# Attention with 64x32 tiles, groups of three, and value sums in two banks

**Profile.** One profiled execution on the slowest core, in us unless ns is written; L12 is line 12 of the kernel. 1 busy time (PEld: TensorE's weight loads), 2 busy tenths in 40 slices (PEclk: granted clock), 3 DMA queues, 4 the chain that ended last, 5 costly groups with the idle time before them and its releaser, 6 DMA issues.

```text
span 3004.3 us, 53203 instructions
## 1 busy us (share of the span) xinstructions
PE 2819.5 (94%) x21844; PEld 955.0 (32%) x21844; DVE 805.6 (27%) x1182; ACT 2574.9 (86%) x2422; POOL 779.8 (26%) x1421
## 2 busy tenths in 40 slices
PE   7989999999998999999989999999999999999997
PEld 3442222222222222222222222222222222355554
DVE  5751111111122324111222332111323232134411
ACT  4669999999998999999989999999989999844553
POOL 2123222222223233222233332223323223200000
PEclk9989999999999999999999999999999999999999
DMA  5540000000100000011010000101000001121010
GB/s 144 167 146 21 29 28 26 26 26 29 37 26 29 31 26 26 26 47 37 26 31 29 27 26 24 44 31 38 28 18 29 23 24 44 52 87 33 17 33 19
DMA packets 65626, 120.92 MB, mean 40 GB/s; under 512 B 10034, under 2 KB 55180, under 8 KB 63892
## 3 DMA queue, kind: packets, MB, share of 16 engines
q1 hardware_dynamic: 63324, 110.93, 11.7%
q0 software_dynamic: 2048, 6.43, 0.6%
HBM read 67.30 MB, written 51.30 MB: 39 GB/s over the span
## 4 chain that ended last, share of the span: by engine, by line
PE 43%; ACT 34%; issue 16%; DMA 4%; DVE 1%; SPq 1%; POOL 0%; ACTq 0%; POOLq 0%
ACT shared L824 34%; PE ps L738 16%; PE ps L664 6%; PE ps L707 6%; PE ps L715 6%; PE ps L661 5%; PE ps L691 3%; DMA halves<-att_rows 2%; DMA k_halves<-halves 1%; PE ps L607 1%; DVE std L939 0%; PE ps L601 0%; PE ps L622 0%; DMA band_rows<-band_sb 0%; SPq L455 0%
## 5 line engine op out<-in xcount | busy, mean ns | idle before, releaser
L824 ACT ACTIVATE shared<-ps 128x1572 f32<-128x1572 f32 (+1 forms) x1857 | 2256.3, 1322 | 140.4 <-PE ps L661 61.3
L738 PE MATMUL ps<-shared,va 128*32 128x393 f32 x12800 | 1448.2, 528 | 0.2 <-DVE flag_i L971 0.2
L900 POOL TENSOR_TENSOR shared<-shared,e_all 128x310 f32<-128x310 f32 (+19 forms) x1344 | 722.2, 550 | 1691.4 <-ACT shared L824 1686.2
L664 PE MATMUL ps<-qa,ka 48*128 48x393 f16 (+12 forms) x3808 | 634.2, 320 | 52.6 <-ACT shared L824 49.9
L661 PE MATMUL ps<-qa,ka 51*128 51x393 f16 (+18 forms) x3360 | 573.1, 316 | 59.1 <-ACT shared L824 54.7
L738 PEld LDWEIGHTS ps<-shared,va 128*32 128x32 f32 x12800 | 360.5, 149 | 499.4 <-issue 406.8
L664 PEld LDWEIGHTS ps<-qa,ka 48*128 48x128 f16 x3808 | 185.6, 95 | 585.9 <-ACT shared L824 437.2
L661 PEld LDWEIGHTS ps<-qa,ka 51*128 51x128 f16 (+1 forms) x3360 | 155.5, 95 | 619.0 <-ACT shared L824 518.0
L977 DVE COPY xc<-ps 128x393 f32<-128x393 f32 x64 | 36.4, 569 | 1168.3 <-PE ps L738 1168.3
L842 ACT ACTIVATE qa<-ps,b 128x393 f32<-128x393 f32 x256 | 136.5, 586 | 82.6 <-PE ps L707 82.6
L982 DVE RECIPROCAL sq<-sq 128x393 f32<-128x393 f32 x64 | 167.4, 2615 | 2.2
(11 more groups left out here) (137 smaller groups left out, 1344.1 us busy)
## 6 DMA issues: line engine op xcount, KB each, us to landing
qa<-q_halves SPq DMA_DIRECT2D x64, 196.5 KB
ka<-k_halves SPq DMA_DIRECT2D x64, 196.5 KB
att_rows<-std SPq DMA_DIRECT2D x64, 196.5 KB, 2.6
v_rows<-v_sb SPq DMA_DIRECT2D x4, 1600.0 KB, 6.7
va<-v_rows SPq DMA_DIRECT2D x32, 200.0 KB, 16.0
ln_rows<-ln SPq DMA_DIRECT2D x32, 196.5 KB, 5.4
q_halves<-halves SPq DMA_DIRECT2D x32, 196.5 KB, 3.0
k_halves<-halves SPq DMA_DIRECT2D x32, 196.5 KB, 3.9
```

Of the source, the lines that this page charges most:

```text
L664: last = nc.tensor.matmul(out[:, cut:W], ka[r:r + 48, par, k0:k0 + keys], qa[r:r + 48, par, q0 + cut:q0 + W], start=True, stop=True, tile_ ...
L738: last = nc.tensor.matmul(ps[quad:quad + 32, O_PS, 0:W], va[0:keys, par, :, kt], pr[0:keys, g % SLOTS_PR, j], start=(kt == 0), stop=(kt == ...
L824: nc.scalar.activation(pr[:, g % SLOTS_PR, 0:m], ps[:, b0:b0 + m, 0:W], ACT.Exp, scale=1.0 / (LIFT * LIFT)).then_inc(s_exp, 1)
L900: nc.gpsimd.tensor_tensor(p, p, e_all[0:keys, n % HEADS, t:t + z - a], ALU.mult).then_inc(s_biased, 1)
```

**Timings so far.**

| what | value |
|---|---|
| time, median of 3 runs (lowest to highest) | 3004.4 us (3003.92 to 3008.26) |
| the profiled execution: its time, its span | 3005.91 us, 3004.3 us |
| TensorE matmuls busy | 2819.5 us (94%) |
| ScalarE busy | 2574.9 us (86%) |
| VectorE busy, GpSimd busy | 805.6 us, 779.8 us |
| value matmuls (L738): busy, instructions | 1448.2 us, 12800 |
| score matmuls (L661, L664): busy | 573.1 us and 634.2 us |
| share of the chain that ended last | PE 43%, ACT 34%, issue 16% |
| granted TensorE clock, mean | 0.977 of full speed |

**Computes.**

```python
h = tokens(x)                                    # B=4, T=3137 rows, 128 features
def attention(z):                                # HEADS=8, HEAD_DIM=16
    q, k, v = heads(z @ Wq), heads(z @ Wk), heads(z @ Wv)
    attn = softmax(q @ k.T * HEAD_DIM ** -0.5 + bias_table[bucket(key - query)])
    return merge(attn @ v) @ Wo
h = h + attention(layernorm(h))
h = h + experts(layernorm(h))                    # pooled gate, top 2 of 8 experts, 128->512->128, GELU
```

**Modification.** Groups have 3 units each (2 with a guest, which takes the third bank), and the ring has 10 slots of 3 instead of 8 of 4. A score tile of up to 48 or 51 rows by 128 keys is split in matmuls of 32 keys each, and the row half (0 or 64) alternates from unit to unit across groups. The value product of 128 keys is split in two of 64 keys, the lower half summed in bank 6 and the upper in bank 7; the lower sums have semaphores of their own, and VectorE copies the lower bank and then adds the upper one. A turn of TensorE takes at most one batch, and none where a guest stands, unless a batch has come to a lag of HOLD groups. Rows 65 to 127 of the last key tile's values are set to zero, since the halves are now always 64 rows.

```diff
@@ -27,8 +27,9 @@
 REACH = 91
 HALF_BITS = 0x3FFFFFFF
 ROOT = 2.0 ** 62 * 1.355
-GMAX = 4
-SLOTS_PR = 8
+GMAX = 3
+SLOTS_PR = 10
+HOLD = 6
 BATCHES = 100
 BAND = P + 2 * REACH
 PAIRS = 96
@@ -101,8 +102,8 @@
         places += [(q + 1 + i // 3) * PASS + (35, 58, 80)[i % 3] for i in range(4 * CH)] + [(q + 14) * PASS + 58]
     groups, guest_at, u = [], {}, 0
     while u < len(units):
-        size = GMAX - len(groups) % 2
-        if size == GMAX and len(guest_at) < len(places) and u >= places[len(guest_at)]:
+        size = GMAX
+        if len(guest_at) < len(places) and u >= places[len(guest_at)]:
             guest_at[len(groups)] = len(guest_at)
             size = GMAX - 1
         groups.append(list(range(u, min(u + size, len(units)))))
@@ -178,7 +179,7 @@
         with ctx:
             shared = sbuf(ctx, "shared", [P, B * TP])
             xt = shared[0:50].rearrange("p (b t) -> p b t", b=B)
-            pr = shared[:].rearrange("p (g j w) -> p g j w", g=SLOTS_PR, j=GMAX)
+            pr = shared[:, 0:SLOTS_PR * GMAX * W].rearrange("p (g j w) -> p g j w", g=SLOTS_PR, j=GMAX)
             w_emb = sbuf(ctx, "w_emb", [50, P])
             wq = sbuf(ctx, "wq", [P, P])
             wk = sbuf(ctx, "wk", [P, P])
@@ -327,6 +328,8 @@
             s_biased = semaphore(held, "f_band")
             s_pv = primed(held, "f_pv", BATCHES)
             s_o = primed(held, "f_o")
+            s_o_low = semaphore(held, "f_o_low")
+            s_pv_low = semaphore(held, "f_pv_low")
             s_shuf = semaphore(held, "f_shuf")
             s_inv = semaphore(held, "f_inv")
             s_norm_o = semaphore(held, "f_norm_o")
@@ -364,7 +367,7 @@
             spare += [s_wc, s_hsel, s_n2, s_n2k, s_h, s_xc, s_h_mm, s_xc_mm, s_sq, s_var, s_std, s_rstd, s_ln, s_qk_mm, s_qk_sq, s_hi, s_lo,
                       s_norm_mm, s_norm, s_v_mm, s_v, s_band_mm, s_right, s_shift, s_band, s_hid, s_hid_mm, s_eo, s_eo_mm]
 
-            GUEST_PS, LATE_PS, HID_PS, EO_PS = 3, 6, 0, 4
+            LATE_PS, HID_PS, EO_PS = 6, 0, 4
             GUESTS = 4 * CH + 1
             EW = 16 * 8
             NU = 2 * CH
@@ -387,7 +390,7 @@
             LATE_MAX, LATE_EXP, LATE_POOL, LATE_GATE, LATE_GEXP, LATE_PICK = 36, 36, 37, 39, 39, 40
             LATE[LATE_GATE] = B * GUESTS - 1
 
-            O_PS = 7
+            O_PS = 6
             NLD = 10
             AHEAD = 2
             DELAY = 2
@@ -655,14 +658,16 @@
                         keys = min(P, T - kt * P)
                         k0, q0 = kt * P, c * W
                         cut = min(max(k0 - REACH - q0, 0), W)
-                        r = 64 * (j % 2)
+                        r = 64 * (u % 2)
                         out = ps[0:keys, GMAX * (g % 2) + j]
-                        if cut > 0:
-                            last = nc.tensor.matmul(out[:, 0:cut], ka[r:r + 51, par, k0:k0 + keys], qa[r:r + 51, par, q0:q0 + cut],
-                                                    start=True, stop=True, tile_position=(r, 0))
-                        if cut < W:
-                            last = nc.tensor.matmul(out[:, cut:W], ka[r:r + 48, par, k0:k0 + keys], qa[r:r + 48, par, q0 + cut:q0 + W],
-                                                    start=True, stop=True, tile_position=(r, 0))
+                        for x in range(0, keys, 32):
+                            y = min(x + 32, keys)
+                            if cut > 0:
+                                last = nc.tensor.matmul(out[x:y, 0:cut], ka[r:r + 51, par, k0 + x:k0 + y], qa[r:r + 51, par, q0:q0 + cut],
+                                                        start=True, stop=True, tile_position=(r, x))
+                            if cut < W:
+                                last = nc.tensor.matmul(out[x:y, cut:W], ka[r:r + 48, par, k0 + x:k0 + y], qa[r:r + 48, par, q0 + cut:q0 + W],
+                                                        start=True, stop=True, tile_position=(r, x))
                     last.then_inc(s_score, 1)
 
                 def visit(k, bank):
@@ -729,28 +734,42 @@
                         pe.wait_ge(s_chain, 8)
                     if kt == 0:
                         pe.wait_ge(s_vld[par], (n // 2 + 1) * 16)
-                        pe.wait_ge(s_o, at(m // KT))
-                    for u in batches[m]:
-                        n, kt, c = units[u]
-                        keys = min(P, T - kt * P)
-                        quad = 32 * (c % 4)
-                        g, j = place(u)
-                        last = nc.tensor.matmul(ps[quad:quad + 32, O_PS, 0:W], va[0:keys, par, :, kt], pr[0:keys, g % SLOTS_PR, j],
-                                                start=(kt == 0), stop=(kt == KT - 1), tile_position=(0, quad))
+                    for half in range(2):
+                        r = 64 * half
+                        if kt == 0 and m > 0:
+                            if half == 0:
+                                pe.wait_ge(s_o_low, m // KT)
+                            else:
+                                pe.wait_ge(s_o, at(m // KT))
+                        for u in batches[m]:
+                            n, kt, c = units[u]
+                            quad = 32 * (c % 4)
+                            g, j = place(u)
+                            last = nc.tensor.matmul(ps[quad:quad + 32, O_PS + half, 0:W], va[r:r + 64, par, :, kt], pr[r:r + 64, g % SLOTS_PR, j],
+                                                    start=(kt == 0), stop=(kt == KT - 1), tile_position=(r, quad))
+                        if half == 0 and kt == KT - 1:
+                            last.then_inc(s_pv_low, 1)
                     last.then_inc(s_pv, 1)
 
                 done = 0
-                for g in range(NG + DELAY + 2):
+                for g in range(NG + DELAY + AHEAD):
                     if g < NG:
                         scores(g)
+                    turn = 1
                     if g in guest_at:
-                        visit(guest_at[g], GUEST_PS)
-                    while done < NB and group_of[batches[done][-1]] + (done % KT == 0) <= g - DELAY - AHEAD:
+                        visit(guest_at[g], GMAX * (g % 2) + 2)
+                        turn = 0
+                    while done < NB:
+                        lag = g - group_of[batches[done][-1]] - (done % KT == 0)
+                        if lag < DELAY + AHEAD or (turn == 0 and lag < HOLD):
+                            break
                         values(done)
                         done += 1
+                        turn = 0
                 while done < NB:
                     values(done)
                     done += 1
+                pe.wait_ge(s_o, at(2 * NBH))
                 pe.wait_ge(s_exp, NG)
                 pe.wait_ge(s_guest, (B - 1) * GUESTS)
                 for U in range(B * NU + 1):
@@ -867,8 +886,14 @@
                 nc.gpsimd.memset(ka[32:64].bitcast(F32), lift_pair).then_inc(s_init, 1)
                 nc.gpsimd.memset(ka[96:128].bitcast(F32), lift_pair).then_inc(s_init, 1)
                 pool.wait_ge(s_init, 2)
-                nc.gpsimd.memset(va[:, :, HD:32], 1.0).then_inc(s_init, 1)
+                nc.gpsimd.memset(va[:, :, HD:32, 0:KT - 1], 1.0).then_inc(s_init, 1)
                 pool.wait_ge(s_init, 3)
+                nc.gpsimd.memset(va[64:P, :, HD:32, KT - 1], 0.0).then_inc(s_init, 1)
+                pool.wait_ge(s_init, 4)
+                nc.gpsimd.memset(va[0:64, :, HD:32, KT - 1], 1.0).then_inc(s_init, 1)
+                pool.wait_ge(s_init, 5)
+                nc.gpsimd.memset(va[64:LAST, :, HD:32, KT - 1], 1.0).then_inc(s_init, 1)
+                pool.wait_ge(s_init, 6)
 
                 def step(b, s):
                     n0 = b * CH
@@ -973,8 +998,11 @@
                 def drain(q):
 
                     side = q % 2
+                    dve.wait_ge(s_pv_low, q + 1)
+                    nc.vector.tensor_copy(o_sb[:, side], ps[:, O_PS, 0:W]).then_inc(s_o_low, 1)
+                    dve.wait_ge(s_o_low, q + 1)
                     dve.wait_ge(s_pv, BATCHES + KT * (q + 1))
-                    nc.vector.tensor_copy(o_sb[:, side], ps[:, O_PS, 0:W]).then_inc(s_o, 1)
+                    nc.vector.tensor_tensor(o_sb[:, side], ps[:, O_PS + 1, 0:W], o_sb[:, side], ALU.add).then_inc(s_o, 1)
                     dve.wait_ge(s_o, at(q + 1))
                     nc.vector.tensor_copy(tick[:, 0:1], o_sb[:, side, 0:1]).then_inc(s_tick, 1)
                     nc.vector.stream_shuffle(inv[:, side], o_sb[:, side], [HD + i % HD for i in range(32)]).then_inc(s_shuf, 1)
@@ -1082,7 +1110,7 @@
                 dve.wait_ge(s_set3, 2)
                 for g in range(NG + 4):
                     if g in guest_at:
-                        receive(guest_at[g], GUEST_PS)
+                        receive(guest_at[g], GMAX * (g % 2) + 2)
                     if g in drain_at:
                         drain(drain_at[g])
                     if g in max_at:
```

(2 more changed lines are left out.)

**Effect.** Run time went down by 3.9%.

| | median, us | runs | ratio to the kernel before |
|---|---|---|---|
| before | 3006.33 | 4 | |
| after | 2889.38 | 4 | 0.9611, 95% interval 0.9592 to 0.9629 |

The change is 117 us faster. From the page of the kernel after: busy time of TensorE, what the last chain was made of, and the costliest groups (busy, mean ns of one, idle before).

A forecast was written before the change was run, and what follows sets the result against it. ScalarE's exponentials were taken to set the 2404 us attention stage, 2256.3 us busy and 140.4 us idle. 3004 + 29 for smaller groups - 100 of idle time = 2933, stated as 2935 us; range 2895 to 3030 us.

The forecast's parts named there:

- Idle time before ScalarE's exponentials, 100 us to go: Attention stage: about 100 of the 140 us that ScalarE stands idle before exponentials should go, leaving 40.
- Where it stood: ScalarE's idle time was put mostly at 64 pass ends, with two batches in a row at TensorE's lower clock.
- The price of smaller groups, 29 us more: ScalarE in attention: 2166 exponentials in place of 1857, at 1.07 us for three in a row, 29 us more.
- The slack of TensorE, 0.74 us of work per group: TensorE in attention: a score round and a half plus 0.75 of a batch make 0.74 us per 1.07 us.
- switching "should cost less": TensorE in attention: one tile shape for scores and values should make switching between them cheaper; no size given.
- The lower clock in the steady state: TensorE, idle a third of each period, drops its clock: 220 us more, some 3150 us; slower overall had 0.23.

**Why the prediction was wrong.**

The main cause: scores and values have one tile shape, so TensorE no longer loses 0.27 us at the two changes of shape in a turn with a batch; over 1600 batches that is 432 us of its time, by an estimate. Where TensorE sets the pace, a turn with a batch takes 0.99 us, and with either half of the reshaping undone 1.27 to 1.29 us; undoing either one costs 209 or 207 us. With that slack ScalarE sets the pace, and the rule that keeps batches away from guests removes most of what was left. In steps: groups of three alone, with both old shapes and the old rule, took 3088.6 us, 86 us more than the kernel before (they are the price of the second bank); one shape brought that to 2946.1 us, 142 us less; the rule brought that to 2889.4 us, 57 us less. The rule alone, on the kernel before, gave 2957.0 us, 47 us less, and with groups of three and only half of the reshaping it gave nothing (3098.7 and 3096.6 us).

The predicted 2935 us with a range of 2895 to 3030 was 46 us too slow, and the measured 2889.4 us lies 6 us below the range.

- Idle time before ScalarE's exponentials, 100 us to go: right in size, from 140.4 to 36.0 us, but not for the reason given, so the fit is in part luck.
- Where it stood: wrong. The prediction put most of it at the 64 pass ends, from one such place. The waits before exponentials in the kernel before (us in all, times, longest):
```profile
ACT shared L824 <- PE ps L661: 61.3, 56, 8.5
ACT shared L824 <- PE ps L664: 59.7, 66, 1.7
```
Of these 122 gaps, 96 stand directly behind a guest, 70 us together: there a guest and a batch shared a turn, 2.12 us long against ScalarE's 1.22 us. Three, 23.5 us together, are turns in which the guest waited for its load of `att_rows`. Only 12 are of the kind that the prediction took for all, two batches in a row at a pass end at the lower clock, 1.67 us each and 20 us together.
- The price of smaller groups, 29 us more: this is the term that failed. The exponentials' busy time fell by 9 us, so the term was off by 38 us, which is nearly all of the miss. It was worked out from the busy time before as if that were ScalarE's own work. The same 2167 exponentials were busy for 2247.2 us with TensorE ahead and for 2336.4 and 2338.0 us with TensorE late: records that overlap hide waiting. Free of guests and without idle time, 78 exponentials of three took 82.00 us after the change, 1.05 us each where 1.07 was reckoned, and 165 of before took 201.87 us, so per unit both cost 0.35 us. Smaller groups aren't free all the same: with the value matmuls of the kernel before cut short, its 1857 exponentials were busy for 2233.7 us (one run), 13.5 us below the 2247.2 us of 2167. So the kernel before hid some 22.6 us of waiting or more in its 2256.3 us, and the change took away more of that than the smaller groups added.
- The slack of TensorE, 0.74 us of work per group: right in direction. The prediction treated the change of shape as a side remark (switching "should cost less"), though the rows gave its price: 0.83 us for a batch of 0.66 us, and 0.44 us for scores of 0.33 us. The same sum with two shapes gives 2281 us for groups of three against 2145 us for four and three: groups of three alone make TensorE's work longer. The Trainium skill, "TensorEngine Tiling (Array Packing)", Key Properties, says: "Changing tiling mode (not just tile) drains the TensorE". The traces agree: no time is lost between tiles of one shape (with 128x32 tiles throughout a turn takes 1.17 us, three rounds of scores at 0.17 us and a batch of 0.66 us), and 0.27 us per turn with a batch is lost between two shapes.
- The lower clock in the steady state, as the way to slower: it didn't come. The granted clock was 1.00 in most stretches of 100 us and 0.984 over the whole; TensorE was busy for 88% of the span.

What remains: of the 36.0 us of idle time, three gaps of 8.3, 8.3 and 9.0 us make 25.6 us, and each stands behind a guest that waited 7.1 to 7.8 us for its load of `att_rows`, a wait that the change didn't shorten (4.7 to 6.4 us before). One of the three guests:
```profile
1510.89 1.68 PE L696 MATMUL ps<-halves,wo 128*128 128x393 f32 x2 [7.17 <-DMA halves<-att_rows]
```

What the 0.27 us is made of isn't shown. With two shapes the weight loads of a batch start with its first matmul (both at 1504.83 us in the kernel before), and with one shape, where TensorE catches up, 0.16 us ahead of it (1541.07 and 1541.23 us); no run separates later loads from other lost time. Nor were all combinations of the steps taken, so the split of the 117 us holds for the order given.

**What to carry to other kernels.**

Where two kinds of small matmuls take turns on TensorE, try one tile shape for both, here even at the price of four times as many score matmuls: look for starts further apart than the streaming between them. Here a reshaping in two halves gave nothing until both were done, so don't judge it by one half. And a rare extra matmul did best in a turn of its own: what counts is whether the longest turn is shorter than what the next engine has in hand. Before you price a change from a place where an engine stood, count how many such places the trace has.

**What the runs showed that was not expected.**

- Busy time isn't work: exponentials of one shape and number (2167) showed 2247 to 2338 us, longest where the engine ahead was late, and single ones on average 1142 to 1297 ns, shortest there.
- Less work in a matmul can cost time: with values cut to 16 queries the granted clock stayed at about half through the attention (0.50 to 0.52 in every stretch of 100 us that was looked at), after the engine had streamed little in each turn, and the kernel took 3055.7 us in its one run, though PE still reads as 87% busy.
- The 12 score matmuls of a group and the 16 of a batch, in tiles of 64x32, have their weight loads issued in 0.13 and some 0.36 us, and 34,000 more matmuls left only 1.8 us of idle time before value matmuls.
